# Graph network and expert kernel: records turned inside the neighbour sums, first combine loads issued by the attention

## The chip, the cores and the metric

One core of one Trainium2 chip. The metric is the device time of one execution in microseconds, as the median of several runs, smaller being better. The core has TensorE (PE; its weight loads are shown apart as PEld), VectorE (DVE), ScalarE (ACT), GpSimd (POOL) and SyncE (SP), each with an instruction queue of its own, and 16 DMA engines that all queues share. The engines wait for each other by counting semaphores.

## The reference

Nodes: 12500 with 256 features. A first layer normalises x, sums over 212500 weighted edges into each node (scaled by the square roots of the degrees) and adds the result to x. Its output, x1 here, is normalised again and goes through a mixture of four experts whose gates come from graph attention.

```python
deg_isqrt = max(segment_sum(1, dst), 1) ** -0.5
x = x + deg_isqrt * segment_sum((deg_isqrt * layernorm(x))[src] * edge_weight, dst)
u = layernorm(x)
scores = attention over edge_index of (u @ W_gat), layernorm, mean over heads
gate   = softmax of the two best of four scores, 0 for the others
out = x + sum_e gate[e] * (gelu(u @ W1[e] + b1[e]) @ W2[e] + b2[e])
```

## The kernel before

The nodes lie in 98 tiles of 128 (NT = 98), and edges have been sorted into chunks of 128 edges that all belong to one tile of nodes: 1880 chunks for the first layer (gnn), 1192 for the attention (gat). A record of an edge has three words (gnn: source node, lane in the tile, weight) or two (gat). The records lie in DRAM by chunk and are needed with the edges on the partitions.

**Turning the records** (turn_records, lines 357 to 379, and RecordTurn, lines 310 to 354) is a block of its own between the sorting and the neighbour sums. A piece is 128 chunks: one load into one of four slots (line 332), a transpose per word on TensorE into one of two PSUM buffers (line 342), and one or two copies by ACT into the record tile (line 352). There are 15 pieces of gnn, loaded from POOL's queue, and 10 of gat, loaded from SP's. A block ends when all its engines have arrived; only then does the next one begin.

**Neighbour sums** (neighbour_sum, line 1108 on) work in 235 steps of 8 chunks (GROUP), in four slots. ACT copies the step's source numbers to integers and its lanes and weights to a small tile (lines 1143 and 1145). POOL issues eight indirect gathers of 128 rows of 1 KB each (line 1133). VectorE builds the 128 x 128 spreading matrices (line 1170), TensorE multiplies them with the gathered rows (line 1156), and VectorE adds the products to agg, the sums of all 98 tiles (line 1178), after it has cleared agg once (line 1162). POOL may start step s when the products of step s-4 are made.

Router, greatest scores and attention follow. **Attention** (line 1612 on) makes messages from rows, a tile of 1192 x 20 words a partition (line 1839 counts messaged), and beside them runs 24 of the 49 pairs of tiles of expert 3; the other three experts were done before. When the last message has been summed, VectorE alone works out the gates (lines 1855 to 1898). SP's list in this block ends with the last store of an expert result.

**Combine** (line 2002 on) is the last stage: 14 steps of 7 tiles (TG). Step s needs y of its tiles, the results of all experts from DRAM (7 x 128 rows of 4 KB, 3584 KB; from step 6 on only three experts, 2688 KB), and x1 (896 KB, tile res). Both have two slots, s % 2. VectorE does 28 multiply-adds of 128 x 256, seven for each expert, into res (line 2074), and ACT stores res to the output (line 2083). The last pairs of expert 3, numbers q = 24 to 47 (LATE), are computed in this stage: TensorE makes the hidden part and the product of each (lines 1965 and 1985; the product is in y_ps, of which there is one), ACT activates it in between (line 1976, hid, of which there is one), and VectorE takes the product with its bias into the tile kept (line 1993). Two takes go into each step of VectorE, one ahead of the multiply-adds of expert 0 and one ahead of those of expert 2, in steps 0 to 11.

The order is written by hand, engine by engine. SP: for each step wait until the step two before is added, load y, wait until the store of the step two before has landed, load x1 (line 2034); after step 1 two loads of kept rows, 768 and 256 KB (line 2037). ACT, for each step:

```python
for q in range(EARLY + TAKES * step, EARLY + TAKES * (step + 1)):
    if q in LATE:
        experts.activate(act, q, 0, weights, 0)
    if q + 2 in LATE:
        load(q + 2)
if step:
    store(step - 1)
```

In it activate waits until the product of q-1 is made, load issues two token loads of 128 KB (line 2093), and store(step - 1) waits until that step is added. EARLY is 24 and TAKES is 2. TensorE makes the hidden part of q+1 and then the product of q, which waits for the take of q-1.

Of the kernel before, what the change touches and what calls it, by code (L numbers as in the profile page):

```python
# [14 lines left out]
F32 = mybir.dt.float32  # L15
# [6 lines left out]
P = 128  # L22
LOG_P = 7
N = 12500
D = 256
NT = -(-N // P)
# [141 lines left out]
def build(nc, x, src, dst, edge_weight, W_gat, att_src, att_dst, b_gat, ln_gamma, ln_beta,  # L168
# [4 lines left out]
    with top:  # L173
# [37 lines left out]
        with ExitStack() as graph:  # L211
            chunk_tile["gnn"] = graph.enter_context(nc.sbuf_tensor("chunk_tile_gnn", [1, gnn.chunks], I32))
            with ExitStack() as lists:
                of = lambda s, n, sh, dt: lists.enter_context(nc.sbuf_tensor(f"{s.name}_{n}", sh, dt))
                tile_of_edge = {s.name: of(s, "tile_of_edge", [P, s.cols], BF16) for s in (gnn, gat)}
                planes = {s.name: of(s, "planes", [P, s.planes, s.cols], BF16) for s in (gnn, gat)}
                tally = {s.name: of(s, "tally", [P, s.cols], F32) for s in (gnn, gat)}
                prepare_grains(nc, gnn, src, dst, edge_weight, planes["gnn"], tile_of_edge["gnn"], bucket_d["gnn"],
                               rec_d["gnn"], C)
                prepare_grains(nc, gat, edge_index[1], edge_index[0], None, planes["gat"], tile_of_edge["gat"],  # L220
                               bucket_d["gat"], rec_d["gat"], C)
                count_edges(nc, gat, tile_of_edge["gat"], tally["gat"], C)
                sort_grains(nc, gat, gnn, tile_of_edge["gnn"], planes, tally, bucket_d, rec_d, chunk_tile, x, xs_d, dis, C)
            agg = graph.enter_context(nc.sbuf_tensor("agg", [P, NT, D], F32))
            with nc.sbuf_tensor("gnn_turned", [P, gnn.words, gnn.chunks], F32) as turned:
                rec["gnn"] = (turned,)
                turn_records(nc, (gnn, gat), rec_d, rec, C)
                neighbour_sum(nc, gnn, xs_d, turned, chunk_tile["gnn"], agg, C)
            router_table(nc, x, agg, dis, x1_d, ut_d, W_gat, att_src, att_dst, tab_d, nodes, C)
        rows = keep("rows", [P, gat.chunks, TAB], F32)  # L230
        last_expert = ExpertWeights(nc, top, (EXPERTS - 1,))
# [4 lines left out]
                            first_experts, last_expert, (W1, b1, W2, b2), C)  # L236
        with ExitStack() as both:
            experts = Experts(nc, both, "ey", ut_d, y_d, 1, 1, 1)
            attention(nc, gat, *rec["gat"], rows, chunk_tile["gat"], nodes, experts, last_expert,
                      b_gat, ln_gamma, ln_beta, C)  # L240
            combine(nc, x1_d, y_d, nodes["gate"], rows, experts, last_expert, out)


def constants(nc, the_chain, pidx, pidx_i, iota_i, iota_f, iota_b, ident, ident_b, later, ones_b, ones_f):
# [65 lines left out]
class RecordTurn:  # L310
# [1 line left out]

    SLOTS = 4

    def __init__(self, nc, ctx, s, rec_d, rec):
# [6 lines left out]
        self.ps = ctx.enter_context(nc.psum_tensor(f"{s.name}_t_ps", [P, 2, 512], F32))  # L322
# [6 lines left out]
    def load(self, pool):  # L329
        for t in range(self.turns):  # L330
            wait(pool, self.turned, t + 1 - self.SLOTS)
            pool.dma_start(self.by_chunk[0:self.here(t), t % self.SLOTS], self.rows[t * P:t * P + self.here(t), :]
                           ).then_inc(self.loaded[t % self.SLOTS], 16)

    def turn(self, pe, ident):
# [9 lines left out]
    def keep(self, act):  # L345
        for t in range(self.turns):
# [10 lines left out]
def turn_records(nc, lists, rec_d, rec, C):  # L357

    with ExitStack() as ctx:
        records = [RecordTurn(nc, ctx, s, rec_d[s.name], rec[s.name]) for s in lists]  # L360
        block = ctx.enter_context(nc.Block())

        @block.gpsimd
        def _(pool):
            records[0].load(pool)

        @block.sync
        def _(sp):
            records[1].load(sp)

        @block.tensor
        def _(pe):
            for r in records:
                r.turn(pe, C["ident"])

        @block.scalar
        def _(act):
            for r in records:
                r.keep(act)


def prepare_grains(nc, s, key_a, other_a, weight_a, planes, tile_of_edge, bucket_d, rec_d, C):
# [722 lines left out]

def neighbour_sum(nc, s, xs_d, rec, chunk_tile, agg, C):

    NC = s.chunks  # L1110
    groups = NC // GROUP
    BANKS = 8
    with ExitStack() as ctx:
# [7 lines left out]
        cleared, indexed, added, spreads, multiplied = (  # L1121
            sem("cleared"), sem("indexed"), sem("added"), sem("spreads"), sem("multiplied"))
        gathered = [sem(f"gathered{k}") for k in range(SLOTS)]
        block = ctx.enter_context(nc.Block())

        @block.gpsimd
        def _(pool):
# [10 lines left out]
        @block.scalar  # L1138
        def _(act):
            def fields(step, slot, i):  # L1140
                chunks = bass.ds(step * GROUP, GROUP)
                wait(act, gathered[slot], 16 * GROUP * i)
                act.activation(index[:, slot], rec[:, 0, chunks], ACT.Copy).then_inc(indexed, 1)  # L1143
                wait(act, spreads, GROUP * (step - SLOTS + 1))
                act.activation(field[:, slot], rec[:, 1:3, chunks], ACT.Copy).then_inc(indexed, 1)
            run_steps(act, groups, fields)

        @block.tensor
        def _(pe):
            def body(step, slot, i):  # L1150
                pe.wait_ge(gathered[slot], 16 * GROUP * (i + 1))
                for g in range(GROUP):
                    done = step * GROUP + g
                    pe.wait_ge(spreads, done + 1)
                    wait(pe, added, done + 1 - BANKS)
                    pe.matmul(part[:, g, 0:D], spread[:, slot % 2, g], got[:, slot, g],  # L1156
                              start=True, stop=True).then_inc(multiplied, 1)
            run_steps(pe, groups, body)
# [450 lines left out]
EARLY = 24  # L1609


def attention(nc, s, number, place, rows, chunk_tile, nodes, experts, weights, b_gat, ln_gamma, ln_beta, C):

    NC = s.chunks
    groups = NC // GROUP
# [16 lines left out]
    with ExitStack() as ctx:  # L1632
# [44 lines left out]
        def _(sp):  # L1677
# [10 lines left out]
            peeled(sp, STEPS // 2 - 1, pair)  # L1688
            pair(STEPS // 2 - 1, last=True)
            sp.wait_ge(experts.stored[0], 16 * STEPS)  # L1690

        @block.gpsimd
        def _(pool):
# [305 lines left out]
                     y).then_inc(stored, 16)  # L1999


def combine(nc, x1_d, y_d, gate, rows, experts, weights, out):


    steps = NT // TG
# [5 lines left out]
    assert len(LATE) % TAKES == 0 and len(LATE) // TAKES <= steps  # L2011
    room = rows[:].rearrange("p c f -> p (c f)")
    kept = room[:, 0:(NT - FIRST * TG) * D].rearrange("p (t f) -> p t f", f=D)
    res = room[:, (NT - FIRST * TG) * D:(NT - FIRST * TG + 2 * TG) * D].rearrange("p (s t f) -> p s t f", s=2, f=D)
    with ExitStack() as ctx:  # L2015
        sb = lambda n, sh, dt: ctx.enter_context(nc.sbuf_tensor(f"co_{n}", sh, dt))
        sem = lambda n: ctx.enter_context(nc.semaphore(f"co_{n}"))
        y = sb("y", [P, 2, TG, EXPERTS * D], F32)
        g = sb("g", [P, 2, TG, EXPERTS], F32)
        loaded = [sem("loaded0"), sem("loaded1")]  # L2020
# [5 lines left out]
        @block.sync  # L2026
        def _(sp):
            for step in range(steps):
                slot, whole = step % 2, step < FIRST
                wait(sp, added, PER * (step - 1))  # L2030
                width = (EXPERTS if whole else E) * D
                sp.dma_start(y[:, slot, :, 0:width], node_rows(y_d, step)[:, :, 0:width]).then_inc(loaded[slot], 16)
                wait(sp, stored[slot], 16 * (step // 2))
                sp.dma_start(res[:, slot], node_rows(x1_d, step)).then_inc(loaded[slot], 16)
                if step == 1:
                    for a, b in ((FIRST * TG, T0), (T1, NT)):
                        sp.dma_start(kept[:, a - FIRST * TG:b - FIRST * TG],
# [17 lines left out]
        def _(dve):  # L2055
            for step in range(steps):
# [78 lines left out]
```

## Time and profile before

| | us |
|---|---|
| median of 3 runs | 7173.56 (7168.74 to 7175.42) |
| the profiled execution | 7185.09 |
| its span, first to last instruction | 7183.3 |
| mean granted TensorE clock | 0.815 |
| PE busy | 5272.1 (73%) |
| DVE busy | 4607.7 (64%) |
| POOL busy | 4316.4 (60%) |
| ACT busy | 1405.9 (20%) |
| DMA, mean over the span | 78 GB/s |

The profile is of one execution, which took 1.8 us more than its span and 11.5 us more than the median. Times of rows are microseconds from the span's start unless marked ns. "Issue" as a releaser means that the engine waited for nothing that the profile shows; SPq and ACTq are DMA issues of those queues. The granted clock is a share of full speed: 0.50 is 1.2 GHz and 1.00 is 2.4 GHz.

### The profile page before, as it was taken

The numbers are of one execution on the slowest core, as the hardware profiler recorded it, in microseconds if no ns is written. First come the engines' busy times: TensorE is split into PE (matmuls) and PEld (weight loads), VectorE is DVE, ScalarE is ACT, GpSimd is POOL, SyncE is SP. The second block draws the span as 40 slices with busy tenths as digits, with TensorE's granted clock in tenths as the row PEclk, the third lists the DMA queues.
The fourth block names the chain that finished last, engine by engine and source line by source line (L and its number), as shares of the span: only waits on it lengthen the run. The fifth ranks groups of instructions, "written<-read, shape, count | busy, mean of one in ns | idle before, by whom it ended". The sixth has DMA issues, their size and how long they took to land. (4 is left out here: it accounts for less than half of the span.)

```text
span 7183.3 us, 120276 instructions
## 1 busy us (share of the span) xinstructions
PE 5272.1 (73%) x33053; PEld 3861.1 (54%) x33222; DVE 4607.7 (64%) x11535; ACT 1405.9 (20%) x3300; POOL 4316.4 (60%) x5214
## 2 busy tenths in 40 slices
PE   6778769984555555555555368999999999778856
PEld 5677757772444444444444265555555555466645
DVE  4788889994555555555555375665555555677767
ACT  0122234440000000000000012222222222255521
POOL 0255557776777777777777406666555555377730
PEclk9776668886777777777777759999999999888878
DMA  1111123333333333333334772111111114600038
GB/s 47 43 40 45 38 80 108 108 90 88 104 104 104 104 104 104 104 104 104 104 104 98 83 213 56 39 39 39 32 38 32 38 32 37 26 25 22 23 133 300
DMA packets 340080, 563.28 MB, mean 78 GB/s; under 512 B 87794, under 2 KB 243319, under 8 KB 331156
## 3 DMA queue, kind: packets, MB, share of 16 engines
q0 software_dynamic: 154224, 270.78, 18.7%
q1 hardware_dynamic: 113438, 230.30, 9.4%
q10 hardware_dynamic: 72066, 57.64, 2.6%
q8 instruction: 205, 3.36, 0.2%
q14 instruction: 147, 1.20, 0.1%
HBM read 451.86 MB, written 106.58 MB: 78 GB/s over the span
## 5 line engine op out<-in xcount | busy, mean ns | idle before, releaser
L1133 POOL DMA_INDIRECT ns_got<-xs_d,ns_index x1880 | 1796.6, 956 | 602.2 <-issue 549.0
L1156 PE MATMUL ns_part<-ns_got,ns_spread 128*128 128x256 f32 x3760 | 1367.3, 541 | 1064.6 <-DMA ns_got<-xs_d,ns_index 1016.4
L1156 PEld LDWEIGHTS ns_part<-ns_got,ns_spread 128*128 128x128 f32 x3760 | 1041.5, 284 | 1390.1 <-issue 1132.8
L1459 POOL DMA_INDIRECT am_got<-tab_d,am_index x1192 | 1135.5, 953 | 777.0 <-ACT am_index L1471 443.9
L1178 DVE TENSOR_TENSOR agg<-agg,ns_part 128x256 f32 x1880 | 792.7, 422 | 1110.0 <-PE ns_part L1156 996.4
L1585 DVE TENSOR_REDUCE am_most<-am_spread 128x4 f32<-128x512 f32 x1192 | 805.7, 690 | 785.3 <-PE am_spread L1520 668.5
L1965 PE MATMUL ex_h_ps<-ex_ut,ex_w 128*128 128x256 f32 x2368 | 743.3, 441 | 0.0
L1985 PE MATMUL ex_y_ps<-ex_w,ex_hid 128*128 128x256 f32 x2368 | 675.6, 408 | 0.6 <-ACT ex_hid L1976 0.6
L839 POOL DMA_INDIRECT rec_gnn<-g_grains,g_index x468 | 522.6, 1117 | 200.0 <-issue 140.1
L839 POOL DMA_INDIRECT rec_gat<-g_grains,g_index x288 | 375.2, 1303 | 331.1 <-ACT g_grains L865 252.8
L1965 PEld LDWEIGHTS ex_h_ps<-ex_ut,ex_w 128*128 128x128 f32 x2368 | 443.2, 208 | 190.7 <-issue 148.1
L1520 PE MATMUL am_spread<-am_side_t,am_head 36*128 36x512 bf16 x1192 | 481.7, 404 | 84.4 <-DVE am_most L1585 84.3
L1170 DVE TENSOR_SCALAR ns_spread<-iota_f,ns_field 128x128 f32<-128x128 f32 x1880 | 507.9, 363 | 11.1 <-issue 11.1
L1985 PEld LDWEIGHTS ex_y_ps<-ex_w,ex_hid 128*128 128x128 f32 x2368 | 404.2, 190 | 167.4 <-issue 113.5
L1143 ACT ACTIVATE ns_index<-gnn_turned 128x8 int32 (+1 forms) x235 | 48.9, 208 | 2260.1 <-DMA ns_got<-xs_d,ns_index 2259.8
L859 ACT ACTIVATE g_ahead<-g_pair_ps 128x512 bf16<-128x512 f32 x672 | 387.9, 597 | 502.9 <-PE g_pair_ps L909 498.8
L1976 ACT ACTIVATE ex_hid<-ex_h_ps,ex_b1c 128x256 f32<-128x256 f32 x592 | 248.0, 470 | 954.5 <-PE ex_h_ps L1965 951.9
L1710 POOL TENSOR_TENSOR as_accs<-as_accs,as_sums 128x20 f32 x1192 | 382.7, 350 | 51.0 <-POOL as_accs L1710 28.7
L937 PE MATMUL g_grid_ps<-g_load,g_one_lane 128*128 128x216 bf16 (+1 forms) x2688 | 330.8, 305 | 75.1 <-DVE g_load L1077 69.7
L1520 PEld LDWEIGHTS am_spread<-am_side_t,am_head 36*128 36x128 bf16 x1192 | 111.2, 93 | 476.7 <-DVE am_most L1585 349.0
L937 PEld LDWEIGHTS g_grid_ps<-g_load,g_one_lane 128*128 128x128 bf16 x2688 | 283.4, 127 | 107.3 <-issue 80.0
L909 PE MATMUL g_pair_ps<-g_match 99*128 99x128 bf16 x2688 | 281.1, 230 | 51.5 <-DVE g_match L1039 27.1
(334 smaller groups left out, 7601.4 us busy)
## 6 DMA issues: line engine op xcount, KB each, us to landing
g_keys<-bucket_gnn SPq DMA_DIRECT2D x52, 792.0 KB
y_d<-ex_y SPq DMA_DIRECT2D x49, 768.0 KB, 4.2
ns_got<-xs_d,ns_index POOLq DMA_INDIRECT x1880, 2.8
g_keys<-bucket_gat SPq DMA_DIRECT2D x32, 792.0 KB
co_y<-y_d SPq DMA_DIRECT2D x6, 3584.0 KB, 16.2
co_y<-y_d SPq DMA_DIRECT2D x8, 2688.0 KB, 12.3
am_got<-tab_d,am_index POOLq DMA_INDIRECT x1192
x_d<-rt_x ACTq DMA_DIRECT2D x14, 896.0 KB, 7.1
```

The source lines that it names most:

```text
L839: pool.indirect_dma_start(rec_d[s.name], bass.IndirectOffsetOnAxis(ap=index[:, slot % 2, j:j + 1], axis=0), grains[s.name][:, slot % 2, j ...
L859: act.activation(ahead[:, g % 4].rearrange("p c e -> p (c e)"), pair_ps[:, g % 4], ACT.Relu).then_inc(ordered, 1)
L937: last = pe.matmul(grid_ps[:, k % 2, 0:Q * GRID].rearrange("p (q g) -> p q g", q=Q), one_lane[:, k % 2, c // 2, :, c % 2], load[:, k % 2, ...
L1133: pool.indirect_dma_start(got[:, slot, g], None, xs_d, bass.IndirectOffsetOnAxis(ap=index[:, slot, g:g + 1], axis=0)).then_inc(gathered[sl ...
L1156: pe.matmul(part[:, g, 0:D], spread[:, slot % 2, g], got[:, slot, g], start=True, stop=True).then_inc(multiplied, 1)
L1170: dve.tensor_scalar(spread[:, slot % 2, g], C["iota_f"][:], field[:, slot, 0, g:g + 1], field[:, slot, 1, g:g + 1], ALU.is_equal, ALU.mult ...
L1178: dve.tensor_tensor(at, at, part[:, g, 0:D], ALU.add).then_inc(added, 1)
L1459: pool.indirect_dma_start(got[:, slot, g, 0:TABW], None, tab_d, bass.IndirectOffsetOnAxis(ap=index[:, slot, g:g + 1], axis=0)).then_inc(ga ...
L1520: pe.matmul(spread[:, unit % 2].rearrange("p c q -> p (c q)"), head[:, h], side_t[:, (slot + 1) % 2, half * HALF * P:(half + 1) * HALF * P ...
L1585: dve.tensor_reduce(most[:, h, half * HALF:(half + 1) * HALF], spread[:, unit % 2], AX.X, ALU.max).then_inc(reduced, 1)
L1965: last = pe.matmul(self.h_ps[:, f // 2, f % 2], weights.w1[:, k, half, f * P:(f + 1) * P], self.ut[:, slot, half], start=(half == 0), stop ...
L1985: last = pe.matmul(self.y_ps[:, odd, t], self.hid[:, odd, f, t * P:(t + 1) * P], weights.w2[:, k, f], start=(f == 0), stop=(f == self.FO - 1))
```

## The change

First, the block of turning is gone. neighbour_sum makes the two RecordTurn objects, with PSUM taken from its own eight banks. SP loads all 25 pieces, gnn first. TensorE turns all 25 pieces and waits until they are kept before its first product. ACT keeps the first gnn piece, copies index and field of steps 0 to 3, then keeps the other 24 pieces, then goes on with step 4.

Second, y and res of the combine move into the room of rows (class Gated), and kept gets a tile of its own. At the end of SP's list in the attention, behind its wait for the stores of expert results, SP waits until all messages are made and issues y and x1 of steps 0 and 1. The combine issues them from step 2 on.

Third, the takes move by one step: steps 1 to 12 of VectorE instead of 0 to 11. ACT's list in the combine is not touched by the diff.

```diff
@@ neighbour_sum
+        first = RecordTurn(nc, ctx, s, rec_d[s.name], recs[s.name], part[:, 0:2])
+        second = RecordTurn(nc, ctx, gat, rec_d[gat.name], recs[gat.name], part[:, 2:4])
         block = ctx.enter_context(nc.Block())
+
+        @block.sync
+        def _(sp):
+            first.load(sp)
+            second.load(sp)
...
-            run_steps(act, groups, fields)
+
+            first.keep(act, range(1))
+            act.wait_ge(first.kept, 1)
+            for k in range(SLOTS):
+                fields(k, k, 0)
+            first.keep(act, range(1, first.turns))
+            second.keep(act, range(second.turns))
+            act.wait_ge(first.kept, first.turns)
+            with act.Fori(1, groups // SLOTS) as i:
+                for k in range(SLOTS):
+                    fields(i * SLOTS + k, k, i)
+            for step in range(groups // SLOTS * SLOTS, groups):
+                fields(step, step % SLOTS, step // SLOTS)
 
         @block.tensor
         def _(pe):
+            first.turn(pe, C["ident"])
+            second.turn(pe, C["ident"])
+            pe.wait_ge(first.kept, first.turns)
+            pe.wait_ge(second.kept, second.turns)
+
@@ attention, SP
             sp.wait_ge(experts.stored[0], 16 * STEPS)
+            sp.wait_ge(messaged, groups)
+            for step in range(2):
+                gated.load_y(sp, step, EXPERTS * D)
+                gated.load_x(sp, step)
@@ the combine's tiles and loads
+class Gated:
+    def __init__(self, nc, ctx, x1_d, y_d, rows):
+        room = rows[:].rearrange("p c f -> p (c f)")
+        w = 2 * TG * EXPERTS * D
+        self.x1_d, self.y_d = x1_d, y_d
+        self.y = room[:, 0:w].rearrange("p (s t f) -> p s t f", s=2, f=EXPERTS * D)
+        self.res = room[:, w:w + 2 * TG * D].rearrange("p (s t f) -> p s t f", s=2, f=D)
+        self.loaded = [ctx.enter_context(nc.semaphore(f"co_loaded{k}")) for k in range(2)]
+
+    def load_y(self, sp, step, width):
+        sp.dma_start(self.y[:, step % 2, :, 0:width], node_rows(self.y_d, step)[:, :, 0:width]
+                     ).then_inc(self.loaded[step % 2], 16)
+
+    def load_x(self, sp, step):
+        sp.dma_start(self.res[:, step % 2], node_rows(self.x1_d, step)).then_inc(self.loaded[step % 2], 16)
@@ combine
-        y = sb("y", [P, 2, TG, EXPERTS * D], F32)
+        kept = sb("kept", [P, NT - FIRST * TG, D], F32)
...
             for step in range(steps):
-                slot, whole = step % 2, step < FIRST
-                wait(sp, added, PER * (step - 1))
-                width = (EXPERTS if whole else E) * D
-                sp.dma_start(y[:, slot, :, 0:width], node_rows(y_d, step)[:, :, 0:width]).then_inc(loaded[slot], 16)
-                wait(sp, stored[slot], 16 * (step // 2))
-                sp.dma_start(res[:, slot], node_rows(x1_d, step)).then_inc(loaded[slot], 16)
+                slot = step % 2
+                if step > 1:
+                    sp.wait_ge(added, PER * (step - 1))
+                    gated.load_y(sp, step, (EXPERTS if step < FIRST else E) * D)
+                    sp.wait_ge(stored[slot], 16 * (step // 2))
+                    gated.load_x(sp, step)
...
                 for e in range(EXPERTS):
-                    q = EARLY + TAKES * step + e // TAKES
+                    q = EARLY + TAKES * (step - 1) + e // TAKES
```

## Rows read from the trace of the kernel before

**Rows 1.** The page's costliest groups, and POOL's waits from 1684 to 4060.

```profile
L1133 POOL DMA_INDIRECT ns_got<-xs_d,ns_index x1880 | 1796.6, 956 | 602.2 <-issue 549.0
...
L1178 DVE TENSOR_TENSOR agg<-agg,ns_part 128x256 f32 x1880 | 792.7, 422 | 1110.0 <-PE ns_part L1156 996.4
...
POOL ns_got L1133 <- PE ns_part L1156: 36.8, 102, 3.5
```

**Rows 2.** Timeline, 1656 to 1710: start us, us, engine, line, what [idle before].

```profile
1657.00 2.24 POOL L332 DMA_DIRECT2D gnn_t_by_chunk<-rec_gnn  x4 [11.03 <-DVEq L359]
...
1660.75 0.91 PE L342 MATMUL gnn_t_ps<-ident,gnn_t_by_chunk 128*128 128x128 f32 x3 [39.42 <-DMA gnn_t_by_chunk<-rec_gnn]
...
1661.70 0.49 ACT L352 ACTIVATE gnn_turned<-gnn_t_ps 128x384 f32<-128x384 f32 x1 [36.69 <-PE gnn_t_ps L342]
...
1683.65 0.21 ACT L1143 ACTIVATE ns_index<-gnn_turned 128x8 int32<-128x8 f32 x1 [0.28 <-PEq L359]
1683.77 0.20 ACT L1145 ACTIVATE ns_field<-gnn_turned 128x16 f32<-128x16 f32 x1
...
1684.84 1.03 POOL L1133 DMA_INDIRECT ns_got<-xs_d,ns_index  x1 [12.66 <-ACT ns_field L1145]
...
1688.93 20.96 DVE L1162 MEMSET agg<- 128x25088 f32 x1 [64.17 <-issue]
```

**Rows 3.** Last message; then stretches: us, busy by engine, granted clock, DMA share, GB/s.

```profile
6874.70 0.31 DVE L1839 TENSOR_TENSOR as_msg<-rows,as_msg 128x128 f32<-128x128 f32 x1
...
6889.00:6931.00 42.00, 0.00 (x0) 0.00 (x0) 39.56 (x45) 2.10 (x3) 0.17 (x1) 0.50 0.00 0
...
7090.00:7140.00 50.00, 43.25 (x196) 36.27 (x195) 39.99 (x98) 9.40 (x24) 0.00 (x0) 1.00 0.89 313
```

**Rows 4.** Timeline of the last stage, steps 10 and 11.

```profile
7117.73 0.17 DVE L2059 COPY co_g<-top 128x28 f32<-128x28 f32 x1
...
7119.56 0.47 ACT L1976 ACTIVATE ey_hid<-ey_h_ps,ex_b1c 128x256 f32<-128x256 f32 x1 [6.60 <-PE ey_y_ps L1985]
...
7120.48 0.54 ACTq L2083 DMA_DIRECT2D out_dram<-rows  x1
...
7131.55 0.37 SPq L2034 DMA_DIRECT2D rows<-x_d  x1
...
7134.05 0.18 DVE L2059 COPY co_g<-top 128x28 f32<-128x28 f32 x1
...
7136.75 5.83 DVE L2074 SCALAR_TENSOR_TENSOR rows<-co_y,co_g,rows 128x256 f32<-128x256 f32 x14
...
7142.50 0.69 DVE L1993 TENSOR_TENSOR rows<-ey_y_ps,ex_b2r 128x512 f32<-128x512 f32 x1
```

**Rows 5.** Timeline of the last stage, its start.

```profile
6931.67 2.09 ACTq L2093 DMA_DIRECT2D ey_ut<-ut_d  x4
...
6939.04 5.44 PE L1965 MATMUL ey_h_ps<-ey_ut,ex_w 128*128 128x256 f32 x16 [57.09 <-DMA ey_ut<-ut_d]
...
6952.37 0.69 DVE L1993 TENSOR_TENSOR rows<-ey_y_ps,ex_b2r 128x512 f32<-128x512 f32 x1 [20.49 <-PE ey_y_ps L1985]
```

**Rows 6.** Timeline of the last stage where a take came late.

```profile
7029.94 0.68 DVE L1993 TENSOR_TENSOR rows<-ey_y_ps,ex_b2r 128x512 f32<-128x512 f32 x1
...
7030.77 3.69 PE L1985 MATMUL ey_y_ps<-ex_w,ey_hid 128*128 128x256 f32 x16
```

**Rows 7.** Timeline of the end, and landings of the stores of line 2083.

```profile
7148.82 0.17 DVE L2059 COPY co_g<-top 128x28 f32<-128x28 f32 x1
...
7175.74 2.86 DVE L2074 SCALAR_TENSOR_TENSOR rows<-rows,co_g 128x256 f32<-128x256 f32 x7
...
DMA to landing us min/median/max: 5.3/12.0/15.7
```

**Rows 8.** TensorE behind a gap, and the stretch 7038 to 7040 (columns of rows 3).

```profile
7036.92 5.41 PE L1965 MATMUL ey_h_ps<-ey_ut,ex_w 128*128 128x256 f32 x16 [2.47 <-DMA ey_ut<-ut_d]
...
7038.00:7040.00 2.00, 2.00 (x7) 1.62 (x6) 0.00 (x0) 0.00 (x0) 0.00 (x0) 0.53 1.08 360
```

More of the change, by code:

```diff
@@ L226, in build @@
                 rec["gnn"] = (turned,)
-                turn_records(nc, (gnn, gat), rec_d, rec, C)
-                neighbour_sum(nc, gnn, xs_d, turned, chunk_tile["gnn"], agg, C)
+                neighbour_sum(nc, gnn, gat, xs_d, rec_d, rec, chunk_tile["gnn"], agg, C)
             router_table(nc, x, agg, dis, x1_d, ut_d, W_gat, att_src, att_dst, tab_d, nodes, C)
@@ L238, in build @@
             experts = Experts(nc, both, "ey", ut_d, y_d, 1, 1, 1)
+            gated = Gated(nc, both, x1_d, y_d, rows)
             attention(nc, gat, *rec["gat"], rows, chunk_tile["gat"], nodes, experts, last_expert,
-                      b_gat, ln_gamma, ln_beta, C)
-            combine(nc, x1_d, y_d, nodes["gate"], rows, experts, last_expert, out)
+                      b_gat, ln_gamma, ln_beta, gated, C)
+            combine(nc, y_d, nodes["gate"], gated, experts, last_expert, out)
 def constants(nc, the_chain, pidx, pidx_i, iota_i, iota_f, iota_b, ident, ident_b, later, ones_b, ones_f):
@@ L313, with __init__ @@
     SLOTS = 4
-    def __init__(self, nc, ctx, s, rec_d, rec):
+    def __init__(self, nc, ctx, s, rec_d, rec, ps):
         sb = lambda n, sh, dt: ctx.enter_context(nc.sbuf_tensor(f"{s.name}_t_{n}", sh, dt))
@@ L321, in __init__ @@
         self.by_chunk = sb("by_chunk", [P, self.SLOTS, P * s.words], F32)
-        self.ps = ctx.enter_context(nc.psum_tensor(f"{s.name}_t_ps", [P, 2, 512], F32))
+        self.ps = ps
         self.loaded = [sem(f"loaded{k}") for k in range(self.SLOTS)]
@@ L327, in here, with load @@
         return min(P, self.s.chunks - t * P)
-    def load(self, pool):
+    def load(self, sp):
         for t in range(self.turns):
-            wait(pool, self.turned, t + 1 - self.SLOTS)
-            pool.dma_start(self.by_chunk[0:self.here(t), t % self.SLOTS], self.rows[t * P:t * P + self.here(t), :]
+            wait(sp, self.turned, t + 1 - self.SLOTS)
+            sp.dma_start(self.by_chunk[0:self.here(t), t % self.SLOTS], self.rows[t * P:t * P + self.here(t), :]
                            ).then_inc(self.loaded[t % self.SLOTS], 16)
@@ L343, in turn, with keep @@
             last.then_inc(self.turned, 1)
-    def keep(self, act):
-        for t in range(self.turns):
+    def keep(self, act, pieces):
+        for t in pieces:
             act.wait_ge(self.turned, t + 1)
@@ L354, in keep @@
             last.then_inc(self.kept, 1)
[L357 to L379, printed above, removed]
 def prepare_grains(nc, s, key_a, other_a, weight_a, planes, tile_of_edge, bucket_d, rec_d, C):
@@ L1104, in _, with neighbour_sum @@
                     edges.finish(dve)
-def neighbour_sum(nc, s, xs_d, rec, chunk_tile, agg, C):
+def neighbour_sum(nc, s, gat, xs_d, rec_d, recs, chunk_tile, agg, C):
+    rec, = recs[s.name]
     NC = s.chunks
@@ L1609, with attention @@
 EARLY = 24
-def attention(nc, s, number, place, rows, chunk_tile, nodes, experts, weights, b_gat, ln_gamma, ln_beta, C):
+def attention(nc, s, number, place, rows, chunk_tile, nodes, experts, weights, b_gat, ln_gamma, ln_beta, gated, C):
     NC = s.chunks
@@ L1999, in store, with combine @@
                      y).then_inc(stored, 16)
-def combine(nc, x1_d, y_d, gate, rows, experts, weights, out):
+class Gated:
[11 more added lines that the diff above has]
+        sp.dma_start(self.res[:, step % 2], node_rows(self.x1_d, step)).then_inc(self.loaded[step % 2], 16)
+def combine(nc, y_d, gate, gated, experts, weights, out):
     steps = NT // TG
@@ L2010, in combine @@
     TAKES = 2
[L2011 to L2014, printed above, removed]
+    assert len(LATE) % TAKES == 0 and len(LATE) // TAKES < steps
+    y, res, loaded = gated.y, gated.res, gated.loaded
     with ExitStack() as ctx:
@@ L2017, in combine @@
         sem = lambda n: ctx.enter_context(nc.semaphore(f"co_{n}"))
-        y = sb("y", [P, 2, TG, EXPERTS * D], F32)
+        kept = sb("kept", [P, NT - FIRST * TG, D], F32)
         g = sb("g", [P, 2, TG, EXPERTS], F32)
-        loaded = [sem("loaded0"), sem("loaded1")]
         stored = [sem("stored0"), sem("stored1")]
```

## Prediction

> **What bounds the kernel now.** I read the page's costliest groups first, then who waited for whom in the neighbour sums, then the timeline around the two places that the diff touches, and stretches of the last stage. The costliest group is the gather of the neighbour sums on POOL: 1880 gathers, 1796.6 us busy and 602.2 us idle before them, of which 549.0 is "issue" and so nobody's wait [rows 1]. That is 0.96 + 0.30, 1.26 us a gather, back to back. The waits for a free slot are 36.8 us in 102 pieces, and VectorE sat idle 1110.0 us in front of its adds [rows 1]. So POOL sets this stage, it ends a constant time after POOL started, and what counts is the first gather. The reader is to see in [rows 2] that the first load of the turning is issued at 1657.0 and that the first gather comes only at 1684.84.
>
> The last stage is bound by TensorE and ScalarE in turn. Each combine step has two expert pairs, so a step takes 16.3 us (7117.73 to 7134.05), and its scale-adds stop for the middle take [rows 4]. The DMA engines are busy 0.89 of the time at 313 GB/s [rows 3]: near their limit, not at it. Ahead of the stage lie 42 us (6889 to 6931) in which VectorE works out the gates alone and nothing is moved, 0 GB/s [rows 3].
>
> **First part: turning inside the neighbour sums.** Removed: one block with its barrier, and POOL's 15 loads (now SP's, which issues all 25). Moved past: on ACT, the index and field copies of the first four steps go ahead of 24 of the 25 pieces. New first gather: the first turn began 3.75 us after its load's issue, and its copy out was over at 1662.19 [rows 2]; a wait on ACT's own count and two copies of 0.2, 0.6 in all; then the 0.87 that lie between the end of the first field copy (1683.97) and the gather (1684.84) [rows 2]. That makes 1663.7, **21.2 us earlier**.
>
> What covers the rest? POOL may run 32 gathers (four slots) ahead, 40.3 us, so it needs slot 0 back at 1704. VectorE's clearing of agg ended at 1709.89 [rows 2]; its row begins at 1688.93, but I take the longest it can be, from the first copies of that block on, 26.1 us. From the new block's start it ends at 1683. The turning lasted till 1683.6 with loads from two queues; SP's queue alone must issue 25 at 0.56 us (four in 2.24, [rows 2]), 14 us, so between nothing and 10 us is added, and I take 3, for TensorE waited for landings and not for issues. The first product is then at about 1687, and VectorE, which idles more than it works, is faster a step than POOL; 16 us of slack are left. Were that cover gone, each us past 1704 would come off the 21.2. Router, greatest scores and attention shift with it.
>
> **Second part: the first loads.** SP now issues y and x1 of steps 0 and 1 when the last message is made, 6874.7 to 6875.0 [rows 3]. They are 9.2 MB, at the 313 GB/s of [rows 3] 29 us: done by 6905, hidden under the gates up to 6931. If they were not, step 0 would wait as now. Two things follow. VectorE does step 0 at once and without takes, 11.7 us, over by 6943.5. And TensorE, whose first tokens were issued at 6931.67 and used at 6939.04 [rows 5], meets only the 1 MB of kept rows beside them: between 3.75 us (the load of [rows 2]) and 7.4 I take 3.8, the uncrowded one. The first take goes from 6952.37 to 6948.8.
>
> **The takes move by a step, and ACT's order does not.** Before, step s of VectorE took pairs 24+2s and 25+2s; now it takes 22+2s and 23+2s. ACT's list is untouched: in its step s it activates 24+2s and 25+2s and then stores result s-1. Activating 25+2s waits for the product of 24+2s; there is one y_ps buffer, so that product waits for take 23+2s, which now lies in the middle of VectorE's step s. So store s-1 is issued behind that middle, where before it went out 2.8 us into step s (7117.73 to 7120.48, [rows 4]). Behind that store waits SP (slot s+1 is slot s-1), behind SP's x1 load all scale-adds of step s+1, and behind those the next middle take. That is a closed ring:
>
> first scale-add to middle take, 5.8 (7136.75 to 7142.50, [rows 4]);
> a late take to the next hidden activation, 4.6 (7029.94, product 7030.77 to 7034.46, [rows 6]);
> from there to the store's issue, 0.9 (7119.56 to 7120.48, [rows 4]);
> the store's landing: 5.3 alone, the smallest of its line [rows 7], or 11.1 beside a y load (7120.48 to 7131.55, [rows 4]). In the ring the y load of the next step was issued 5 us before the first scale-add and is over by then; 256 KB of tokens are beside the store, 0.8 us at 313 GB/s. I take 6.1, nearest to the store alone;
> x1's landing up to the first scale-add, 5.2 (7131.55 to 7136.75, [rows 4]).
>
> Sum **22.6 us** a step in place of 16.3. TensorE then idles 5 to 6 us in each ring, and behind 2.47 us without work, before 7036.92, the granted clock fell to 0.53 [rows 8], the lower level (1.2 GHz). There 16 expert matmuls take 5.44 in place of 3.69 [rows 5, 6], 1.7 more in the ring. I take half of that: **23.4 us**.
> The Trainium skill (TensorE: Matmul & The Clock Gate, HAM oscillation) says that waits for DMA between bursts of matmuls put the engine back to half clock on every round; by it alone the ring would be 24.3, and the sum 9 us more.
> It speaks against this change, and [rows 8] agrees with it once.
>
> Now the stage in order. Take 24 at 6948.8, take 25 at 6956.9, the next product 8.2 later, 6965.1; store 0 issued 6966.0, landed 6972.1; first scale-add of step 2 at 6977.3. To that of step 12 it is ten rings, 234 us, to 7211.3, and 1.0 more because store 11 follows store 10 closely. Step 12 itself 12.3, step 13 (no take, loads in time) 0.3 + 11.7, and from the last scale-add to the end 4.7 as before (7178.6 to 7183.3, [rows 7]): 7241.3 against 7183.3, **58 us later**. In it is already what the change saves: the steps behind the last take, two in 29.8 us before (7148.82 to 7178.60, [rows 7]), are one.
>
> **Sum.** The profiled execution is 7185.1 us (span 7183.3). 7185.1 - 21.2 + 58.0 = 7221.9. It lies 11.5 above the median of the runs, 7173.6, so on the median 7210.
>
> **Rivals.**
> Faster: the new wait is hidden and the stage stays bound by the expert pairs. The last take is then 3.6 us earlier and 14.9 of tail fall away, 18.5 here and 21.2 in front: **7134**. It decides at one place: from the middle take to the next first scale-add there must be no more than 16.3 - 5.8 = 10.5 us. My terms give 4.6 + 0.9 + 6.1 + 5.2 = 16.8, and with the store's smallest landing 16.0. For it speaks the 42 us of idle DMA ahead of the stage, which take 9.2 MB out of a crowded one. Chance 0.09.
> The Trainium skill (DMA: Bandwidth & Descriptors, Rules for kernel authors) has the rule to issue a DMA early, compute, and wait for it late, so that its fixed cost overlaps; taken alone it gives this outcome.
> The first loads obey it, but [rows 4] show how late the store is that the next ones hang on.
> About the same: landings shorter than any seen, ring 18.5 to 21: 7162 to 7187. Chance 0.08.
> By that page's fit, 2.0 us and the bytes over 436 GB/s, store and load would land in 4.1 us each and the ring would be 20.3.
> Slower by far: stores meet y loads and the clock is low throughout, 5.8 + 6.3 + 0.9 + 11.1 + 5.2 = 29.3, ten times 5.9 more: **7269**. For it: 12.0 is the median landing of the line [rows 7]; against it the order of the loads in the ring. Chance 0.10.
> The front part brings nothing, because the turning on one queue outlasts the four slots by as much as POOL had gained: ring as forecast, **7231**. Chance 0.05.
> Forecast, ring 21.5 to 25.5: 0.68.
>
> **Numbers.** About 0.2% (14.3 us) is what can be told from no change: 7159 to 7188. Faster 0.09, same 0.08, slower 0.68 + 0.10 + 0.05 = 0.83. One us of ring is 10 us of time; a ring of 21.2 to 26 with a front part of 18 to 22 gives 7187 to 7239. I give 7184 to 7242, with the faster rival and the slowest outside.
>
> **What would show it.** Right: the first gather at 1663.7, no wait of POOL near 1704; in the last stage "DMA rows<-x_d" in front of the scale-adds of steps 2 to 12, some 10 us a step, each x1 load issued 6 us behind a store, out stores 22 to 25 us apart, DMA share near 0.65, granted clock under 1.00 in places. Wrong: steps of 16.3 us released by takes and an end before 7165, or stores that land in 11 us. A first gather behind 1670, or over 5 us of waiting for ns_part near 1704, would refute the first part.

## The result, and the profile after

The changed kernel's median is 7210.97 us (15 runs, 7187.48 to 7235.53); the kernel before, run beside it, has 7176.4 (15 runs, 7161.93 to 7192.19). The ratio is 1.0051 with a 95% interval of 1.0039 to 1.0064: slower by 37 us, 28 to 46. The forecast was 7210 in a range of 7184 to 7242.

Where the time went, each stretch measured from its first instruction in the two profiles:

| stretch | before | after | difference |
|---|---|---|---|
| start to the first gather | 1684.8 | 1660.8 | -24.0 |
| first gather to the router's first load | 2432.0 | 2426.8 | -5.2 |
| router's first load to the last stage | 2814.9 | 2804.7 | -10.2 |
| last stage to the end | 251.6 | 310.9 | +59.3 |
| span | 7183.3 | 7203.2 | +19.9 |

The two rows in the middle are not the change's (see the two parts apart, below), and neither is 0.8 us of the first. Without them the profiles give -23.2 + 59.3 = +36, which is what the medians give.

The timeline of the changed kernel at the new first gather, against [rows 2]:

```profile
1655.69 8.13 SPq L332 DMA_DIRECT2D gnn_t_by_chunk<-rec_gnn  x10
1658.12 1.55 PE L342 MATMUL ns_part<-ident,gnn_t_by_chunk 128*128 128x128 f32 x6 [38.49 <-DMA gnn_t_by_chunk<-rec_gnn]
1659.07 0.49 ACT L352 ACTIVATE gnn_turned<-ns_part 128x384 f32<-128x384 f32 x1 [34.88 <-PE ns_part L342]
1659.59 0.21 ACT L1126 ACTIVATE ns_index<-gnn_turned 128x8 int32<-128x8 f32 x1
1659.70 0.20 ACT L1128 ACTIVATE ns_field<-gnn_turned 128x16 f32<-128x16 f32 x1
...
1660.79 0.98 POOL L1116 DMA_INDIRECT ns_got<-xs_d,ns_index  x1 [15.64 <-ACT ns_field L1128]
1660.98 20.96 DVE L1162 MEMSET agg<- 128x25088 f32 x1 [37.05 <-ACT ns_field L1128]
...
1681.91 0.20 ACT L352 ACTIVATE gat_lane<-ns_part 128x40 bf16<-128x40 f32 x1
...
1681.98 4.19 DVE L1170 TENSOR_SCALAR ns_spread<-iota_f,ns_field 128x128 f32<-128x128 f32 x16
1682.47 9.62 PE L1156 MATMUL ns_part<-ns_got,ns_spread 128*128 128x256 f32 x32 [0.70 <-DVE ns_spread L1170]
```

One piece turned, two copies, and POOL starts. The other 24 pieces are turned under the gathers, and they end (1682.1) at the same time as the clearing of agg (1681.9): neither makes the other late.

Who waited for whom in the last stage of the changed kernel, 6892 to 7203 (engine and tile, what it waited for, us in all, times, the longest):

```profile
ACT ey_hid L1980 <- PE ey_y_ps L1989: 224.5, 23, 15.1
DVE rows L2094 <- DMA rows<-x_d: 111.5, 11, 11.6
...
PE ey_y_ps L1989 <- DVE co_kept L1997: 48.5, 10, 6.1
```

In the kernel before the scale-adds waited 22.4 us in all for x1, here 111.5 in eleven waits, and a new wait has appeared: TensorE's product for a take, ten times. One turn of the forecast ring, from the first scale-add of one step to that of the next, in the timeline of the changed kernel (its x1 load is line 2022, its out store 2103, its activation 1980):

```profile
6938.12 5.83 DVE L2094 SCALAR_TENSOR_TENSOR rows<-rows,co_g 128x256 f32<-128x256 f32 x14 [9.57 <-DMA rows<-x_d]
6943.86 0.68 DVE L1997 TENSOR_TENSOR co_kept<-ey_y_ps,ex_b2r 128x512 f32<-128x512 f32 x1
6944.69 6.73 PE L1989 MATMUL ey_y_ps<-ex_w,ey_hid 128*128 128x256 f32 x16 [4.07 <-DVE co_kept L1997]
6950.20 0.17 DVE L2079 COPY co_g<-top 128x28 f32<-128x28 f32 x1
6951.46 0.47 ACT L1980 ACTIVATE ey_hid<-ey_h_ps,ex_b1c 128x256 f32<-128x256 f32 x1 [13.95 <-PE ey_y_ps L1989]
6952.33 0.45 ACTq L2103 DMA_DIRECT2D out_dram<-rows  x1
6956.99 0.37 SPq L2022 DMA_DIRECT2D rows<-x_d  x1
6962.22 5.83 DVE L2094 SCALAR_TENSOR_TENSOR rows<-rows,co_g 128x256 f32<-128x256 f32 x14 [9.99 <-DMA rows<-x_d]
```

Read it downwards: each line is released by the one above it (but for the copy at 6950.20, the start of the next step, which then has nothing to add to). The store at 6952.33 belongs to the step whose sums were complete at 6926. VectorE stands still for 10 us of 24. The last of the eleven such waits is ten rings after this one, 23.63 us a ring (6938.12 to 7174.45), and the last sums follow it, up to 7198.5:

```profile
7174.45 5.82 DVE L2094 SCALAR_TENSOR_TENSOR rows<-rows,co_g 128x256 f32<-128x256 f32 x14 [9.49 <-DMA rows<-x_d]
...
7195.60 2.86 DVE L2094 SCALAR_TENSOR_TENSOR rows<-co_kept,co_g,rows 128x256 f32<-128x256 f32 x7
```

### The profile page after: what moved, and what is told of

It is laid out like the page before. It is cut to its first block and busy times, and to the rows that moved or that the text cites. A ratio compares the mean times of both kernels' runs of the same rounds, so it can differ in the third digit from the quotient of the medians.

```text
span 7203.2 us, 120434 instructions
## 1 busy us (share of the span) xinstructions
PE 5315.3 (74%) x33221; PEld 3875.3 (54%) x33222; DVE 4607.9 (64%) x11535; ACT 1407.0 (20%) x3300; POOL 4304.8 (60%) x5199
## 5 line engine op out<-in xcount | busy, mean ns | idle before, releaser
L880 PE MATMUL g_pair_ps<-g_not_before,ident_b 128*128 128x512 bf16 x672 | 277.2, 412 | 27.2 <-DVE g_match L1014 22.1
```

## The experiments

All lengths of the last stage are from the first instruction of the combine to the end of the span, in one profile each. The kernel before was run beside every group; its medians there were 7173.06, 7171.98 and 7183.81, so the ratios count. With the 7176.4 beside which the changed kernel was run, a ratio of 0.9970, say, stands for 21.5 us.

| kernel | median | ratio to before | interval | last stage |
|---|---|---|---|---|
| changed | 7211.0 | 1.0051 | 1.0039 to 1.0064 | 310.9 |
| front_only | 7152.7 | 0.9970 | 0.9958 to 0.9981 | 253.3 |
| back_only | 7225.4 | 1.0077 | 1.0060 to 1.0094 | 311.3 |
| takes_kept | 7150.3 | 0.9967 | 0.9957 to 0.9978 | 250.3 |
| store_first | 7129.5 | 0.9942 | 0.9929 to 0.9955 | 234.0 |
| store_between | 7146.9 | 0.9957 | 0.9943 to 0.9971 | 239.1 |
| ring_two_buffers | 7142.5 | 0.9958 | 0.9943 to 0.9972 | 237.4 |
| ring_filler | 7183.0 | 1.0021 | 1.0006 to 1.0035 | 286.1 |
| store_first_two_buffers | 7132.2 | 0.9942 | 0.9925 to 0.9960 | 225.2 |
| store_first_again | 7145.7 | 0.9947 | 0.9927 to 0.9967 | 234.1 |
| store_first_two_buffers_again | 7137.6 | 0.9938 | 0.9917 to 0.9959 | 226.9 |

### The two parts apart

front_only has the neighbour sums of the changed kernel and the attention and combine of the one before; back_only the reverse.

> Edit: only the first part of the change (turning inside the neighbour sums); attention and combine are those of the kernel before. Theory: the first gather starts 23 to 24 us earlier, POOL goes on back to back, everything behind shifts; median 7176 - 23 = 7153. The changed kernel's neighbour sums ended 29 us earlier, and its combine began 39 us earlier, than in the profile before; I expect this extra 5 to 15 us to be scatter between executions and not of the edit, so that the interval holds -23. Rival: the extra is real (a different phase of gathers, products and clock), then -35 to -40, 7140.

> Edit: only the second and third part of the change (first loads by the attention, y and res in the room of rows, takes in steps 1 to 12); the records are turned in their own block as before. Theory: the last stage grows by 59 us as in the changed kernel (251.6 to 310.9) and nothing else moves: 7176 + 59 = 7235, ring 23.6 us. Rival (the two parts are not additive, the ring's length depends on what comes before): a stage under 300 us or over 320 us.

front_only came out at 0.9970, 21.5 us faster (14 to 30), which holds the 23 expected and leaves the rival's 35 outside. back_only has a stage of 311.3 us and a ratio of 1.0077, 55 us slower (43 to 67), which holds 59. The parts add up: 0.9970 x 1.0077 = 1.0047 beside the measured 1.0051.

The 5.2 and 10.2 us of the table's middle rows are answered by the other profiles. From the first gather to the router's first load the eleven profiles of all other kernels lie between 2425.1 and 2427.0, with the new turning or the old one (back_only 2426.1): the one profile of the kernel before, 2432.0, is the odd one. From there to the last stage, where no kernel differs up to the end of the attention's expert pairs, they lie anywhere between 2792.0 (takes_kept) and 2832.3 (store_first_two_buffers_again). That is scatter between executions, and as wide as the effects looked for here: a span alone would mislead, the length of one stage does not.

The front scatters too. The last indirect transfer of the sorting, in code that all twelve kernels share, starts anywhere between 1642.2 and 1653.5, and so the first gather of the ten kernels with the new turning lies between 1658.9 and 1670.1. Measured from that transfer, though, the first gather comes 16.6 us later in each of the ten (16.55 to 16.70), and 39.8 and 39.5 us later in the two with the old turning (the kernel before and back_only). The first part of the change is therefore worth 23 us; the 24.0 of the table holds 0.8 us by which that transfer came earlier (1645.01 to 1644.18).

### What closed the ring: the order on ACT, the takes, the single buffer

```diff
# store_first: ACT in the combine
             for step in range(steps):
+                if step:
+                    store(step - 1)
                 for q in range(EARLY + TAKES * step, EARLY + TAKES * (step + 1)):
                     if q in LATE:
                         experts.activate(act, q, 0, weights, 0)
                     if q + 2 in LATE:
                         load(q + 2)
-                if step:
-                    store(step - 1)
```

> Edit: the changed kernel, with ACT's store of result s-1 in front of the two activations of its step s instead of behind them; nothing else. Ring theory (the store is late because ACT's order puts it behind an activation that hangs on the middle take): the ring opens, combine steps fall from 23.6 us to the 16.3 of two expert pairs, scale-adds no longer wait for x1 loads (111.5 us in the changed kernel, under 10 here), and the last stage, from the first token load (6892.3 in the changed kernel) to the end, falls from 310.9 to 232 us: first take 19.2 us in as there, 190.1 for the 23 others as in the kernel before, 6.5 for the rest of that step, 12.0 for the last step, 4.7 for the last store. Median 7211 - 79 = 7132. Rival (bandwidth: one step's loads and stores need more than 16.3 us whatever the order): steps stay above 20 us and the median above 7180. Second rival (the store in front blocks the activations, since it waits for the whole step before): TensorE gets its hid late, steps of 18 to 20 us, median 7155 to 7175.

The stage fell to 234.0 us, the median to 7129.5; against the changed kernel the two ratios give 0.9892, 78 us. Nothing else than the place of one DMA issue in ACT's list was edited. Its timeline, one step:

```profile
7042.52 0.17 DVE L2079 COPY co_g<-top 128x28 f32<-128x28 f32 x1
...
7043.03 0.47 ACT L1980 ACTIVATE ey_hid<-ey_h_ps,ex_b1c 128x256 f32<-128x256 f32 x1 [6.60 <-PE ey_y_ps L1989]
...
7044.12 0.45 ACTq L2103 DMA_DIRECT2D out_dram<-rows  x1
7046.95 5.82 DVE L2094 SCALAR_TENSOR_TENSOR rows<-rows,co_g 128x256 f32<-128x256 f32 x14 [3.16 <-DMA rows<-x_d]
...
7056.76 0.37 SPq L2022 DMA_DIRECT2D rows<-x_d  x1
7059.01 0.17 DVE L2079 COPY co_g<-top 128x28 f32<-128x28 f32 x1
```

The store is issued 1.6 us into the step (7042.52 to 7044.12), the x1 load that hangs on it (7056.76) is out before the next step begins (7059.01), and the step is 16.5 us long. A store now takes 12.6 us to the issue of that load, where it takes 4.2 to 6.1 in the ring, and it costs little, for it is no longer in a ring. Two smaller things were missed: the scale-adds still wait 23.2 us in all for x1, where under 10 were expected, and the stage is 2 us longer than the 232 expected. The bandwidth rival is refuted, and so is that of blocked activations.

```diff
# store_between: behind the first activation, in front of the second
                 for q in range(EARLY + TAKES * step, EARLY + TAKES * (step + 1)):
+                    if step and q % 2:
+                        store(step - 1)
                     if q in LATE:
...
-                if step:
-                    store(step - 1)
```

> Edit: the changed kernel, with ACT's store of result s-1 between the two activations of its step s: behind that of pair 24+2s, in front of that of 25+2s. Ring theory: it is the second activation, and it alone, that hangs on the middle take of step s; the first hangs on the take at the start of step s. So the store goes out some 5 to 6 us into step s, the ring is open, steps are 16.3 us, the last stage is 234 us as with the store in front (up to 4 us more for x1 loads that come a little late), median 7130 to 7135. Rival (any activation in front of the store costs): the x1 load lands later than its scale-adds in each of 11 steps, 2 to 4 us a step, stage 255 to 275 us, median 7150 to 7175.

239.1 us: the ring is open, so it is the second activation that closed it. The store goes out later than expected, 7.3 us into the step (7046.87 to 7054.15) and not 5 to 6, and the scale-adds wait 41.1 us for x1 in place of 23.2, as the rival had it in kind. That costs 5.1 us in the stage, between what the two theories said and nearer to the first (234 to 238; the rival 255 to 275). The median, 7146.9, is above the 7135 expected; by the scatter above that can't be told from 7140.

```diff
# takes_kept: VectorE in the combine of the changed kernel
-                    q = EARLY + TAKES * (step - 1) + e // TAKES
+                    q = EARLY + TAKES * step + e // TAKES
```

> Edit: the changed kernel with the takes back in steps 0 to 11 (q = EARLY + 2 * step + e // 2); the first loads stay in the attention, the turning in the neighbour sums. If the move of the takes against ACT's untouched order is what closed the ring, the ring is gone here too: steps of 16.3 us, stores some 3 us into a step. The tail is again two steps of 14.9 us. Last stage about 249 us (251.6 in the kernel before, less 1.6 for the tokens that now land in 5.8 us and up to 2.5 for slips of TensorE). Median 7176 - 24 to 29 (neighbour sums) - 3 = 7145 to 7150. Rival (the early loads or the new place of y and res are what slows the stage): steps stay at 23 us, stage above 290 us, median above 7190.

250.3 us and 7150.3: as expected, without a ring though ACT's order is the old one. So neither the order nor the shift of the takes does harm alone; the two together do. It also shows what the early loads alone are worth while takes stay in step 0: nothing beyond 3 us, since VectorE waits 19.8 us for the first take there.

```diff
# ring_two_buffers: the changed kernel, pairs alternate between two hid and two y_ps
+        experts.rounds = 2
+        experts.hid = sb("hid", [P, 2, experts.FO, experts.TOK], F32)
+        experts.y_ps = ctx.enter_context(nc.psum_tensor("co_y_ps", [P, 2, 2, D], F32))
...
-                    experts.mix(pe, q, 0, weights, 0, n)
+                    experts.mix(pe, q, q % 2, weights, 0, n)
```

(take and activate change in the same way.)

> Edit: the changed kernel with its ACT order as it is, but in the combine two hid tiles and two y_ps buffers for the expert pairs, used in turn. Ring theory: the product of 24+2s then hangs on the take at the start of step s and not on the middle one, activation 25+2s comes within the step before, and store s-1 goes out at most 3 us behind the end of step s-1: the ring is open although ACT's order is untouched. Scale-adds wait for x1 less than 20 us in all (111.5 in the changed kernel), last stage 225 to 240 us in place of 310.9, median 7122 to 7140. Rival (ACT's order alone is at fault, the single buffer has no part in it): ring of 23 us, stage about 310.

237.4 us: the third link, the single buffers, is needed for the ring too. hid and y_ps were doubled together, and by the program each of the two waits that this moves back by a pair (the activation's for a free hid, the product's for a free y_ps) could open the ring alone; which of them did is not shown. Expected and missed: less than 20 us of waits for x1, where there are 44.6, and a median of at most 7140, where it is 7142.5. A store that goes out 2 to 3 us behind the step's end, at 6.0 or 5.1 MB a step, brings its x1 load 2 to 3 us late:

```profile
7043.92 0.17 DVE L2082 COPY co_g<-top 128x28 f32<-128x28 f32 x1
...
7046.48 0.55 ACTq L2106 DMA_DIRECT2D out_dram<-rows  x1
7047.17 5.82 DVE L2097 SCALAR_TENSOR_TENSOR rows<-rows,co_g 128x256 f32<-128x256 f32 x14 [2.35 <-DMA rows<-x_d]
```

### The clock's share of the ring

```diff
# ring_filler: TensorE in the combine of the changed kernel
                 if q + 1 in LATE:
                     hide(q + 1)
+                if q % 2 == 0 and q > EARLY + 2:
+                    for n in range(8):
+                        pe.matmul(filler[:], weights.w1[:, 0, n % 2, 0:P], weights.w2[:, 0, n % 4], start=True, stop=True)
```

> Edit: the changed kernel, ring and all, with eight more matmuls of 128 x 256 in fp32 into a PSUM tile that nobody reads, behind the hidden part of each odd pair, where TensorE waits 4 to 6 us for the middle take; the output is as before. Clock theory: the product behind that wait took 5.1 to 6.7 us in the changed kernel where 3.6 is what it takes at clock 1.00, because the engine had been idle; with the gap filled it takes 3.6 to 3.9, the ring falls from 23.6 to 21 us, the stage from 310.9 to 283, and the median by 25 to 30 us to about 7184. Rival (the product is slow for another reason, or the filler delays it by its own length): ring 23.6 us or more, median 7205 to 7220.

286.1 us in place of 310.9, and by the two ratios (1.0021 and 1.0051) 22 us off the time: work that nobody reads made the kernel faster. The medians, 7183.0 and 7211.0, are 28 us apart, but they come from different groups of runs. Its timeline late in the stage:

```profile
7092.57 3.62 PE L2074 MATMUL co_filler<-ex_w 128*128 128x256 f32 x16
...
7096.96 3.69 PE L1989 MATMUL ey_y_ps<-ex_w,ey_hid 128*128 128x256 f32 x16 [0.78 <-DVE co_kept L1997]
...
7111.16 5.82 DVE L2098 SCALAR_TENSOR_TENSOR rows<-rows,co_g 128x256 f32<-128x256 f32 x14 [7.81 <-DMA rows<-x_d]
...
7131.88 5.82 DVE L2098 SCALAR_TENSOR_TENSOR rows<-rows,co_g 128x256 f32<-128x256 f32 x14 [7.76 <-DMA rows<-x_d]
```

Its busy times by window (us; busy of PE, PEld, DVE, ACT, POOL; granted clock; DMA share; GB/s):

```profile
7007.00:7132.00 125.00, 108.53 (x485) 90.30 (x484) 76.49 (x187) 18.79 (x48) 0.00 (x0) 1.00 0.70 248
```

The same view of the changed kernel:

```profile
7031.00:7126.00 95.00, 67.21 (x259) 54.17 (x258) 50.92 (x124) 12.62 (x33) 0.00 (x0) 0.87 0.61 216
```

The critical product, the one behind the wait for the middle take, takes 3.69 us, this ring 20.7 (7111.16 to 7131.88), and the clock is 1.00. Where a gap was left even so (2.10 us before 6971.08, with the wide y loads) the product took 5.37.

Not all of the 24.8 us is the clock's. Over ten rings the mean fell from 23.63 to 21.05 us. Of these 2.6 us, 2.1 lie between the late take and the activation (6.8 to 4.7), where the product is; 0.55 lie between the store and the x1 issue (5.0 to 4.4), which the filler gives no reason for (see the stores below). So some 20 us of the stage are the clock's.

### A version that beats both kernels

> Edit: both, the store in front of the two activations of ACT's step, and two hid tiles and two y_ps buffers in the combine. Expected where TensorE's own work bounds the stage: a pair takes 7.4 to 7.6 us in place of 8.2, for its hidden part needs not wait 1.0 us for ACT, so 24 pairs save 14 to 18 us, stage 216 to 222. Where the DMA engines bound it: a step moves 6.0 MB in steps 2 to 5 and 5.1 MB after, at the 354 GB/s that the busiest stretch of the kernel before reached 17 and 14.4 us, so 16.3 falls to about 15.3 and the stage to 222 to 230. I expect the second: median 7118 to 7127, against 7129 with the store in front alone. Rival (no gain, DMA already bounds the steps of 16.3): stage 234, median 7129.

> The kernel of store_first once more, on the same chip and in the same rounds as store_first_two_buffers_again, to compare the two directly. Last stage 234 us, median 7130 (7129.5 before).

> The kernel of store_first_two_buffers once more. Its last stage was 225.2 us against 234.0 with the store in front alone, but the medians of the first runs were 7132.2 and 7129.5, on 4 and 5 runs each that scatter by 15 to 19 us. If the 9 us of the stage are real and the rest is scatter, the median is 7121 here, 9 us below store_first_again; if the shorter stage costs as much elsewhere, the two are equal.

With the store in front and two buffers the stage is 225.2 and 226.9 us, against 234.0 and 234.1 with the store in front alone: 7 to 9 us, reproduced, and in the range forecast for steps bound by the DMA engines (302 GB/s over the stage, share 0.86); that these do bound them was not tested by itself. In the medians it is 2.7 us slower once and 8.1 us faster once, with ratios of 0.9942 and 0.9938 against 0.9942 and 0.9947: the intervals overlap, so as a time it is not shown. Both medians are above what was expected: 7132.2 against 7118 to 7127, and 7137.6 against 7121 in a group where the kernel before had 7183.8. Both beat the kernel before, by about 0.6%, and the changed one by 1.1%.

## Why the prediction was right

**The sign and its cause.** The ring was forecast from ACT's list and y_ps, and all three links are now shown by taking each away alone (store_first, takes_kept, ring_two_buffers): 76.9, 60.6 and 73.5 us off the stage. The 60.6 is smaller because the takes in step 0 keep the longer end, and the 73.5 holds some 9 us that two buffers give without any ring (store_first against store_first_two_buffers). The faster rival needed the ring to be hidden, and it was not. What it said of a stage without a ring is what store_first shows: 7134 was its price, 7129.5 the median, with its 18.5 us of stage saved against [rows 5 to 7] measured as 17.6 (251.6 to 234.0).

**First part.** Forecast -21.2, measured -23.2 from the sorting's last transfer on (39.8 to 16.6 us) and -21.5 in the medians of front_only. The first gather came 2.9 us before the forecast 1663.7: 0.8 of that by the scatter ahead of it, 0.5 because SP issued its first load that much sooner behind the sorting than POOL had (11.5 us and not 12.0), 1.3 because that load landed in 2.4 us and not in 3.75, 0.2 on ACT. Why it landed sooner is not shown. The turning on one queue took 24.0 us (1658.1 to 1682.1) against 22.6 before; I had put 3 more. The first product was at 1682.5 and not 1687, so the cover against 1704 was wider than said, and no wait of POOL stood there.

**First loads.** Hidden, as said: issued from 6835.32 on, and step 0 began 0.2 us into the stage (6892.32 to 6892.54). The tokens landed in 5.8 us (6892.30 to 6898.13) and not in 3.8, so the first take came at 19.2 us and not at 17.1: 2.1 us missed.

**The ring.** Forecast 23.4, measured 23.6, but two of its terms were off against each other:

| term | forecast | measured, mean |
|---|---|---|
| scale-adds to the middle take | 5.8 | 5.8 |
| late take to activation | 4.6 + 0.85 for the clock | 6.8 |
| activation to store | 0.9 | 0.8 |
| store to the x1 issue | 6.1 | 5.0 (4.2 to 6.1) |
| x1 to scale-adds | 5.2 | 5.3 |

That 23.4 came within 0.3 of 23.6 is luck in part: the two errors have opposite signs.

The clock's term was too small by more than half. The product behind the gap took 5.1 to 6.7 us, 5.9 on the mean of ten, 2.3 above 3.6, where I took half of 1.7. The 5.44 us of [rows 5] that I used as the price at the low level were a mixture: for those sixteen matmuls the clock was 0.50 up to 6942, 0.73 in the next microsecond and 1.00 from 6943 on. The ten products of the ring were mixtures too, at 0.51 to 0.72 on the mean. The first of them, at 6944.69, ran at 0.51 almost throughout and took 6.73:

```profile
6945.00:6951.00 6.00, 6.00 (x15) 4.75 (x15) 5.26 (x14) 0.00 (x0) 0.00 (x0) 0.51 0.33 132
```

The Trainium skill (TensorE: Matmul & The Clock Gate, HAM oscillation) had the engine back at half clock on every round of such a loop. All ten critical products of the changed kernel were slow, 0.51 to 0.72, so the trace agrees, though here TensorE waits for a take that waits for a load, and the product behind each slow one ran at full clock again (3.6 to 3.7 us). The full price instead of half of it was the better choice.

The store's landing was mis-sized the other way. The trace has a landing for seven of the thirteen stores of that line, those of even steps:

```profile
DMA to landing us min/median/max: 4.1/4.3/4.3
```

In [rows 7] the same seven have 5.3, 12.0 and 15.7; the 5.3 is the last of them, at 7163.77, which had the end of an x1 load beside it (7161.55, 5.2 us), so the 5.3 that the prediction took for a store alone was not one. The stores of odd steps have no landing on record, but their x1 loads are issued 4.7, 5.8, 5.9, 5.6 and 6.1 us behind them, those of even steps after 4.2 to 4.35. So the forecast of 6.1 fits the slowest of one kind and none of the other. In the slow ones the bytes are nearly all moved in 4 us, and then a trickle goes on that keeps the equal of one DMA engine in sixteen busy (share 0.07). The store issued at 7044.51, its first stretch and its last:

```profile
7045.00:7048.00 3.00, 3.00 (x16) 2.64 (x15) 0.00 (x0) 0.20 (x1) 0.00 (x0) 1.00 1.04 341
7048.50:7050.00 1.50, 1.50 (x9) 1.32 (x8) 0.00 (x0) 0.00 (x0) 0.00 (x0) 1.00 0.07 24
```

The SP queue issues the x1 load at 7050.44. Why this happens to stores of odd steps, and in ring_filler only to the first of ten, stays open.

The Trainium skill (DMA: Bandwidth & Descriptors, Anatomy of one DMA, a fit for transfers that GpSimd issues) has 2.0 us plus the bytes over 436 GB/s, 4.1 us for 896 KB. For the stores of even steps, issued by ACT, the trace agrees (4.1 to 4.3); for the x1 load with a y load right behind it (5.2) it does not.

**The end and the sum.** From the first scale-add of step 12 to the end 28.8 us (7174.45 to 7203.2), forecast 29.0. The stage: forecast 309.6, measured 310.9. The other signs came as said: a DMA share of 0.64 over the ten rings (forecast 0.65) and a granted clock of 0.88. That 7210 met 7211.0 to 1 us is luck: 2 us more saved in front, 1.3 us more lost in the stage and the scatter of the medians (the kernel before moved from 7173.6 to 7176.4) happen to cancel. What the profiles bear out is each part to 3 us, not the total to 1.

## What to carry to other kernels

When a consumer is moved by a step, walk every other engine's list in the same stage: a DMA issue that stands behind a wait in program order inherits that wait, and with single buffers the chain can come round to where it started. A ring is priced by adding its links once; to open it, remove whichever link is cheapest to remove, here the place of one store. And judge by the length of the stage, not by the span, where the rest of a long program scatters more than the effect.

## What was not expected of the hardware

Filling TensorE's wait with eight unused matmuls a ring held the granted clock at 1.00 in place of 0.87 late in the stage. The stage became 24.8 us shorter (310.9 to 286.1), some 20 of them by faster products.

A 896 KB store with little beside it takes 4.1 to 4.3 us to land, or up to 1.8 us more when a last trickle is left. In the kernel before, six of the seven landings on record took 10.9 to 15.7 us. The stores of the ring landed in less than half that time, and the stage was longer all the same: each of them was waited for.

The stretch from the router's first load to the last stage, the same instructions up to the early loads, took from 2792 to 2832 us in twelve profiles; what sets it was not looked into.
